# Binary-weight MLP and FFT attention on eight cores: the loads of own tokens moved from ScalarE's DMA queue to SyncE's, four behind each stored tile

### Which function is being tuned?

```python
# x: (4, 8192, 1024) f32
xn = layernorm(x)
k, v, q = (fft(xn @ W.T + b) for W, b in ((Wk, bk), (Wv, bv), (Wq, bq)))
kv = cumsum(k * v, axis=1)                 # over the tokens of a batch
r = kv * conj(q)
attn = real(ifft(r / (1e-9 + norm(r)))) / sqrt(1024)
h = concat([xn, -xn])
h = 2 * relu(s0 * h @ pm1(k0))             # pm1: True -> 1, False -> -1; 4096 features
h = 2 * relu(s1 * h @ pm1(k1))             # 4096 features
return x + attn + s2 * h @ pm1(k2)         # 1024 features
```

### Which lines change?

In the kernel before, chunks 42 to 63 are loaded by ScalarE, each one begun right behind the activation that normalizes chunk c (so at 37 to 58), one at a time. After the change SyncE begins them: behind the store of the normalized tile t, it issues four loads (42 to 45 for t = 1, and so on, two for t = 6), and only then the transposing DMAs of the tile. SyncE reaches this point when all four chunks of tile t are normalized. The order on the queue becomes store, four loads, eight transposes, store.

```diff
@@ block.sync
         for t in range(1, NST):
             write_own(t)
+            for c in range(NTC * ln_own(t) + 6, min(NTC * ln_own(t) + 10, NTC * N_LN)):
+                load_x(sync, c)
             transpose_own(t)
             store_transposed(t)
@@ block.scalar, normalize
                 sc.activation(dst[:, j * D:(j + 1) * D], xring[x_slot(c)][:], AF.Identity,
                               scale=rstd[b][:, j:j + 1], bias=shift[b][:, j:j + 1]).then_inc(s_xn, 1)
-                if c >= X_WIDE + 1 and c + 5 < NTC * N_LN:
-                    load_x(sc, c + 5)
```

### What did one profiled run look like?

One profiled execution on the slowest core, in us unless ns is written; L12 is line 12 of the kernel. 1 busy time (PEld: TensorE's weight loads), 2 busy tenths in 40 slices (PEclk: granted clock), 3 DMA queues, 4 the chain that ended last, 5 costly groups with the idle time before them and its releaser, 6 DMA issues.

```text
span 3033.9 us, 58040 instructions; the slowest of 8 cores (3016.2 to 3034.4 us)
## 1 busy us (share of the span) xinstructions
PE 2933.7 (97%) x22445; PEld 2183.9 (72%) x22472; DVE 1270.2 (42%) x2579; ACT 898.2 (30%) x1188; POOL 246.4 (8%) x324
## 2 busy tenths in 40 slices
PE   6999989999999999999999999999999999999997
PEld 3433434468886788688868886888688868886883
DVE  6478988873326212611351234124412432152213
ACT  6458979864212111201221121112111301030110
POOL 7212212211100000000000000000000000000000
PEclk8889999999999999999999999999999999999999
DMA  9566999847745644564456446544654474446442
GB/s 290 178 219 207 238 235 261 257 148 230 244 131 177 225 151 133 179 224 153 130 187 216 150 132 197 206 153 130 222 184 149 138 241 155 153 140 229 154 150 107
DMA packets 203082, 561.67 MB, mean 185 GB/s; under 512 B 54336, under 2 KB 56384, under 8 KB 199232
## 3 DMA queue, kind: packets, MB, share of 16 engines
q1 hardware_dynamic: 163808, 414.30, 43.7%
q0 software_dynamic: 35840, 132.14, 13.2%
q10 hardware_dynamic: 3168, 11.54, 1.3%
HBM read 463.52 MB, written 85.98 MB: 181 GB/s over the span
## 4 chain that ended last, share of the span: by engine, by line
PE 87%; DMA 5%; DVE 3%; issue 2%; ACT 2%; SPq 1%; ACTq 0%; DVEq 0%; POOL 0%; POOLq 0%
PE pd L816 65%; PE pd L794 13%; PE pd L682 6%; PE pd L737 1%; DMA xring<-x_extra 1%; SPq L485 1%; DMA xn_dram<-xn_t 1%; DMA xn_f<-xn_dram 1%; PE pd L713 1%; DVE stats L1052 1%; PE pd L598 1%; DMA raw<-kraw 0%; DVE tern L1087 0%; ACT xn_t L861 0%; ACT xn_x L861 0%
## 5 line engine op out<-in xcount | busy, mean ns | idle before, releaser
L816 PE MATMUL pd<-r0P,ring 128*128 128x256 f16 x14336 | 1566.3, 273 | 0.0
L816 PEld LDWEIGHTS pd<-r0P,ring 128*128 128x128 fp8e4 x14336 | 1402.7, 98 | 164.0
L1005 ACT ACTIVATE snap<-pd,s_scales 128x512 f32<-128x512 f32 x384 | 263.5, 687 | 1461.6 <-PE pd L816 1459.5
L1358 DVE SCALAR_TENSOR_TENSOR r1P<-pd,s_scales,snap 128x512 f16<-128x512 f32 x128 | 96.1, 751 | 906.9 <-ACT snap L1005 627.1
L794 PE MATMUL pd<-ring,r1P 128*128 128x512 fp8e4 x1792 | 390.5, 381 | 5.1 <-DVE r1P L1375 5.1
L794 PEld LDWEIGHTS pd<-ring,r1P 128*128 128x128 f16 x1792 | 175.9, 98 | 216.9 <-issue 8.7
L1358 DVE SCALAR_TENSOR_TENSOR b<-pd,s_scales,snap 128x512 f16<-128x512 f32 x128 | 96.1, 751 | 393.6 <-PE pd L816 389.8
L816 PE MATMUL pd<-xn_b,ring 128*128 128x256 f16 x2048 | 235.7, 273 | 0.0
L816 PEld LDWEIGHTS pd<-xn_b,ring 128*128 128x128 fp8e4 x2048 | 200.4, 98 | 23.8
L873 ACT ACTIVATE w8s<-sums,s_scales 128x3072 fp8e4<-128x3072 uint8 x96 | 187.3, 2008 | 17.3 <-DVE sums L1113 15.2
L816 PE MATMUL pd<-xtP,ring 128*128 128x256 f16 x1536 | 183.4, 272 | 7.2 <-ACT snap L1005 7.1
(11 more groups left out here) (156 smaller groups left out, 1966.6 us busy)
## 6 DMA issues: line engine op xcount, KB each, us to landing
ring<-w1c SPq DMA_DIRECT2D x448, 512.0 KB, 3.4
ring<-w0c SPq DMA_DIRECT2D x224, 256.0 KB, 2.6
ring<-w2c SPq DMA_DIRECT2D x112, 512.0 KB, 4.1
raw<-kraw POOLq DMA_DIRECT2D x56, 512.0 KB, 6.9
xring<-x_extra SPq DMA_DIRECT2D x32, 512.0 KB, 7.4
w1c<-w8s POOLq DMA_DIRECT2D x32, 512.0 KB, 7.2
xa<-x_own POOLq DMA_DIRECT2D x32, 512.0 KB, 14.2
out<-xa POOLq DMA_DIRECT2D x32, 512.0 KB, 7.5
```

The source lines that it names most:

```text
L816: mm = te.matmul(bank[:, mi * 256:(mi + 1) * 256], ring[n % RING][:, at:at + 128], rhs, start=(opens and kt == 0 and mi == 0), stop=(close ...
L1005: sc.activation(snap[i][q][:], banks[0][q], AF.Copy, scale=scale).then_inc(s_snap, 1)
L1358: v.scalar_tensor_tensor(dst[q], banks[bk][q], scale, snap[si][q][:], op0=OP.mult, op1=OP.add).then_inc(done, 1)
```

### How fast was the old version?

| | before |
|---|---|
| time, median of 3 runs | 3035.36 us (3035.18 to 3048.98) |
| the profiled execution | span 3033.9 us on the page, cores 3016.2 to 3034.4 us |
| PE busy | 2933.7 us, 97% |
| ACT busy | 898.2 us, 30% |
| DMA queue q1 (hardware) | 414.30 MB, 43.7% of 16 engines |
| DMA queue q0 (software) | 132.14 MB, 13.2% |
| DMA queue q10 (hardware) | 11.54 MB, 1.3% |
| xring<-x_own from ACTq | 22 loads of 512 KB, landing in 5.7 us |
| xring<-x_own from SPq | 10 loads of 512 KB, landing in 8.8 us |
| xn_dram<-xn_t from SPq | 8 stores of 1024 KB, landing in 11.9 us |
| xn_f<-xn_dram from SPq | 64 transposes, landing in 7.5 us |

### Did it help?

Slower: a run takes 1.2% more time than it did.

The changed kernel takes 3074.91 us (median of 4 runs, 3070.49 to 3085.9) against 3035.34 us before, a ratio of 1.012 with a 95% interval of 1.0081 to 1.0159. It is slower, by more than the predicted range of 3029 to 3054 us allowed.

What follows compares the result with a forecast made beforehand. TensorE was taken to bound the stretch, except for waits for transposes at the head of two tiles. Transposes 1 to 5 us later net, counted as 2 x 3 = 6 us more, gave 3041 us, range 3029 to 3054.

Steps and rivals of the forecast that it cites:

- Relieving ScalarE is worth nothing: ScalarE's normalizing activations: the 0.34 us issue of a load runs beside the activation, so taking loads away gains about 0.
- The store lands 2 to 3 us sooner: SyncE's store of a normalized tile: without loads begun ahead of it, it should land perhaps 2 to 3 us sooner.
- The rest of the loads costs the transposes 3 to 6 us: SyncE's queue between store and transposes: what is left of four loads delays the transposes by an estimated 3 to 6 us.
- It counts before two tiles only; the others have slack: TensorE at tile heads: transposes 1 to 5 us later count fully before two tiles, 2 x 3 = 6 us more.
- The worse tail: Loads take 10 us out of the queue in each of four tiles, some 3055 us; slower by over 0.5%: chance 0.13.

### Why was the prediction wrong?

**The main cause.** Moving the loads made them run together with the eight transposes of the tile, and the transposes then took 38.2 us instead of 21.0 (means of 8 cores and four tiles). From the store of a tile to its landed transposes it is 44.9 us instead of 32.5, and the projections of the own tiles took 455.9 us instead of 416.9. These 39.0 us are the loss of 39.6. The plainest test is the changed kernel with one wait added, so that the transposes begin only when the loads have landed. The loads start at the same moment and stand on the same queue, but the overlap is gone: the transposes took 23.4 us, the projections 434.1, and the ratio to the kernel before was 1.0049 where the change alone has 1.012. With the loads on SyncE's queue ahead of the store, the ratio was 1.0018 (0.9992 to 1.0043), and with them issued behind the transposes the kernel took 3038.78 and 3043.36 us. With the loads begun together with the transposes, but on ScalarE's queue with nothing ahead of the transposes, these took 36.4 us and the kernel 3081.72. So neither the queue nor the later moment does it, but the overlap. (That last time is the weakest evidence, since up to 3.5 us per tile of it may be ScalarE's, which waited and issued in the middle of a tile.)

**How the overlap costs time.** Only a part of the loss is TensorE's wait for transposes: 11.4 us per core in the mean, before 2.3. The other transfers in flight landed later too, and with them waited ScalarE, which evicts TensorE's results from PSUM before TensorE can go on. On core 6, whose clock had no stretch at 0.81, the 38.6 us that its projections lost are 13.9 us more of waits for transposes, 10.7 us more of waits for ScalarE's evictions (together 0.9 us more than its idle time grew) and 14.9 us more of busy time for the same work. The last is in the main the clock, which stood at 1.2 GHz for 47.8 us of the stage, before 12.9: 16 matmuls after a wait of 6.33 us took 6.32 us, against 3.62 for the next 16.

**"Relieving ScalarE is worth nothing": right.** Four normalizing activations took 4.63 us without loads between them before and 4.64 after, 1.13 to 1.15 us apart with loads, and the versions with all loads on SyncE's queue are not faster than the kernel before.

**"The store lands 2 to 3 us sooner": right in kind, too small.** From the store's issue to the first transpose it went from 11.5 to 6.8 us, 4.7 sooner.

**"The rest of the loads costs the transposes 3 to 6 us": the step that failed.** This was the delay that what is left of the loads was to bring when the transposes stand behind them. It was 17.2 us, and with the sooner store 12.4 us net, where 1 to 5 were forecast. The sum took the loads as a queue to be stood in, to be left behind after a few us, and priced the transposes at what they take alone. With the transposes held until the loads had landed, they began 16.6 us behind the store, 10.7 us later than with no loads there (5.9), which is what waiting for the 2 MB costs. In flight together, the transposes took 16.2 us more (36.4 against 20.2) on two queues and 18.0 more (38.2 against 20.2) on one. The overlap is dearer than one after the other. How much of the loads is in flight isn't the whole of it: with the loads issued behind the transposes, 6.7 us of overlap with the last of them cost nothing (20.2 us), while in the change it is 10.3 us of overlap, ahead of and beside the first of them.

In the trace of the change the transposes stay slow after the last load has gone. On core 6, for the tile stored at 466.74 us, no load packet starts after 482 us, yet the 256-byte transpose packets that start from 484 to 514 us take 37 to 294 ns in the means of slices of 2 us, over 80 ns in 12 of the 15 slices, against 18 to 49 ns for the same tile before (452 to 474 us). Why they stay slow is open. Nothing tried here tells whether it is the number of transposes waiting together, DMA engines fallen out of step, or something else.

The Trainium skill, "DMA: Bandwidth & Descriptors", section "Issuing engines are not separate DMA queues", says that DMAs begun by ScalarE, SyncE or GpSimd run on the same 16 DMA engines and interleave, whichever engine begins them. The runs agree: 453.3 us of projections with the loads on ScalarE's queue beside the transposes, 455.9 on SyncE's. The reasoning went by queues, and by that rule it should have gone by what is in flight. That the transposes then take nearly twice their time is from the runs.

**"It counts before two tiles only; the others have slack": wrong.** The slack was there but smaller than what was asked of it. The two waits that the prediction looked at, 4.56 and 6.05 us, were those of core 0, one of the two cores that waited at all for transposes. After the change all eight cores did, each in one to three of the tiles 2 to 6. With 12.4 us more per tile, a slack of some 8 us was gone as well (before, on core 0, the transposes of tile 5 had landed at 486.97 us and its first matmul began at 494.98).

Set side by side, the time from store to landed transposes and the projection stage are: 26.1 us, 422.0 us (loads behind the transposes); 32.5, 416.9 (before); 36.1, 423.0 (four together by ScalarE as the store begins); 40.0, 434.1 (transposes held until the loads had landed); 42.1, 453.3 (loads beside the transposes on ScalarE's queue); 44.9, 455.9 (the change). Up to some 36 us little happens. Beyond that the stage grows faster than this one chain explains: from 40.0 to 42.1 us it grows by 19.2, although TensorE waited less for transposes in the second of the two kernels (3.5 us per core against 5.7). It waited for evictions instead, 46.2 us.

**The worse tail.** The prediction's worst case, loads that take 10 us out of the queue in each of four tiles, was near the measured 12.4 us per tile. But four times 10 us is 40, which would be 3075 us, and it was written down as some 3055, with no term for the difference. Its chance of over 0.5% slower was 0.13.

**What the sum left out: the other traffic.** In the projections the stores of converted weights landed in 9.8 us in the mean of all cores, before 6.6. On core 6 ScalarE waited 25.1 us for them, before 2.2, and VectorE 26.0 us for raw weights, before 4.2. That TensorE's longer waits for ScalarE's evictions (38.1 us on this core, before 27.4) come from these waits is the likely reading, not shown wait by wait.

**The clock at 0.81 was not the cause.** Six cores showed long stretches at 0.81 of 2.4 GHz. But cores 6 and 7 had none and lost 38.6 and 37.9 us of projections, and when the same kernel ran again, four cores without such a stretch had a projection stage of 453.5 us and took 3055.8 to 3070.1. The reading that fits is that TensorE at 0.81 fills time in which it would otherwise wait. In the stage the six cores were busy 32.1 us longer than before and idle 7.2 us longer, in the mean; cores 6 and 7 were busy 14.6 us longer and idle 23.7. This was not tested by itself. The falls to 1.2 GHz after waits are another matter: they stand behind most of the 14.9 us of longer work among the 38.6 on core 6. They followed the waits, and the prediction had no term for them.

### What carries over to other kernels?

Before moving a bulk load, look at what will be in flight beside it, not at the queue or the engine that issues it: ahead of a store or behind the transposes the same 2 MB cost nothing measurable here, ahead of the transposes and beside them 39 us in all. Where a chain of store, transposes and a waiting TensorE repeats in every tile, look at its slack on every core, not on one: two cores waited for transposes before, and all eight after. Price a wait of TensorE with the slower matmuls behind it. If a large transfer must come before a latency-bound one, an explicit wait between them can be the cheaper form.

### What was not expected of the hardware?

- Eight transposes of a tile (512 tokens by 1024 features, 2 bytes) took 20.0 to 21.0 us with no loads beside them and 36.4 us with 2 MB of loads on another queue, although letting those loads land first delayed the transposes by only 10.7 us.
- The same 2 MB of loads have very different prices beside a plain store of 1 MB and beside transposes. Begun just ahead of the store, on another queue, they take the way from its issue to the first transpose from 5.9 to 12.8 us, 6.9 more; the transposes take 16.2 more.
- The granted clock stayed at 0.81 from 410 to 560 us on core 0 with TensorE busy 97.7% (146.60 of 150), while core 6 had 0.93 with 86.5%, in the same execution of the same kernel.
- The stretches at 0.81 came by pairs of cores: cores 0 and 1 from 410 to 569 us, 2 and 3 from 233 to 395, 4 and 5 from 379 to 540, with short stretches at 1.2 GHz in between on some, and 6 and 7 not at all in the projections. In the MLP behind them, with TensorE busy nearly without a break on all eight cores, the granted clock was 1.00.
